# Weight chunks from the eighth on loaded by one DMA each instead of two

**Profile.** The page is one execution under the profiler, slowest core; times in us unless marked ns, Lnnn a source line. Parts: engine busy times, 40 slices in busy tenths (PEclk is TensorE's granted clock), DMA queues, the critical chain, the costliest instruction groups (busy, mean ns, idle before and its releaser), DMA issues.

```text
span 160.6 us, 1829 instructions; the slowest of 8 cores (156.2 to 161.2 us)
## 1 busy us (share of the span) xinstructions
PE 146.7 (91%) x564; PEld 94.7 (59%) x564; DVE 101.5 (63%) x179; ACT 65.4 (41%) x144; POOL 40.0 (25%) x48
## 2 busy tenths in 40 slices
PE   6899299999908999999999989999999999999992
PEld 5534146667607567768687757785456666655540
DVE  1064916696756399979396458463976868687511
ACT  3210427443255687584839997422301111101100
POOL 8300000000041926483623879700000000000000
PEclk9999959999995799999999999999999999999999
DMA  5999999986999999999999978663858000000001
GB/s 169 212 322 285 319 361 307 351 278 171 299 364 322 293 334 318 352 344 322 284 290 258 263 187 229 195 215 73 204 200 236 12 0 2 0 0 0 0 0 65
DMA packets 14021, 33.87 MB, mean 211 GB/s; under 512 B 1514, under 2 KB 6698, under 8 KB 14000
## 3 DMA queue, kind: packets, MB, share of 16 engines
q1 hardware_dynamic: 13868, 33.63, 68.3%
q10 hardware_dynamic: 144, 0.13, 0.2%
HBM read 33.32 MB, written 0.43 MB: 210 GB/s over the span
## 4 chain that ended last, share of the span: by engine, by line
PE 64%; DMA 17%; SPq 6%; DVE 4%; ACT 3%; issue 3%; POOL 1%; DVEq 0%; ACTq 0%
PE ps L809 27%; DMA raw<-in_wq 11%; PE ps L858 6%; DMA zt<-in_zt_s 6%; PE ps L829 5%; PE ps L822 5%; PE ps L835 5%; PE ps L870 5%; PE ps L930 4%; PE ps L912 3%; SPq L351 3%; ACT probs L441 2%; POOL probs L387 1%; SPq L328 1%; PE ps L1031 1%
## 5 line engine op out<-in xcount | busy, mean ns | idle before, releaser
L596 DVE TENSOR_TENSOR raw<-raw,ps 128x448 f32<-128x448 int32 (+1 forms) x46 | 28.4, 638 | 9.2 <-PE ps L858 9.0
L387 POOL TENSOR_SCALAR probs<-probs,recip 128x128 f32<-128x128 f32 x32 | 16.2, 524 | 60.1 <-DVE recip L669 60.1
L411 ACT CAST w_hi<-raw 128x1024 fp32r<-128x1024 f32 x26 | 26.4, 1045 | 9.8 <-DMA raw<-in_wq 6.5
L582 DVE TENSOR_TENSOR w_lo<-raw,w_hi 128x1024 fp32r<-128x1024 f32 x18 | 22.2, 1231 | 11.5 <-ACT w_hi L411 11.5
L809 PE MATMUL ps<-raw,xT 128*128 128x448 f32 x64 | 29.1, 540 | 0.1
L858 PE MATMUL ps<-scale_hl,pick 110*128 110x448 f32 (+1 forms) x46 | 27.2, 609 | 0.7 <-ACT sg L526 0.5
L375 POOL TENSOR_TENSOR w_lo<-raw,w_hi 128x1024 fp32r<-128x1024 f32 x8 | 19.3, 2410 | 3.3 <-ACT w_hi L411 3.1
L809 PE MATMUL ps<-raw,cT 128*128 128x512 f32 x24 | 14.7, 768 | 3.5 <-DMA raw<-in_wv 2.8
L809 PE MATMUL ps<-raw,xnT 128*128 128x512 f32 x32 | 16.3, 636 | 0.0
L809 PEld LDWEIGHTS ps<-raw,xT 128*128 128x128 f32 x64 | 12.1, 191 | 5.6 <-issue 4.7
L809 PE MATMUL ps<-raw,hT 128*128 128x512 f32 x28 | 13.8, 592 | 0.0
(11 more groups left out here) (107 smaller groups left out, 206.1 us busy)
## 6 DMA issues: line engine op xcount, KB each, us to landing
raw<-in_wq SPq DMA_DIRECT2D x16, 512.0 KB, 17.1
raw<-in_wo SPq DMA_DIRECT2D x16, 512.0 KB, 19.2
raw<-in_gate_w SPq DMA_DIRECT2D x8, 448.0 KB, 12.1
raw<-in_up_w SPq DMA_DIRECT2D x8, 448.0 KB, 10.4
raw<-in_down_w SPq DMA_DIRECT2D x6, 512.0 KB, 4.4
raw<-in_wk SPq DMA_DIRECT2D x4, 512.0 KB, 7.5
raw<-in_wv SPq DMA_DIRECT2D x4, 512.0 KB, 14.2
raw<-in_down_w SPq DMA_DIRECT2D x2, 256.0 KB, 3.1
```

The lines of the kernel that those rows point to most:

```text
L387: nc.gpsimd.tensor_scalar(probs[:, g % 2, h, :], probs[:, g % 2, h, :], recip[:, g % 2, h:h + 1], 1.0, ALU.mult, ALU.mult).then_inc(s_norm, 1)
L411: nc.scalar.copy(split_of(w_hi, p), raw_of(p)).then_inc(s_hi, 1)
L582: nc.vector.tensor_tensor(split_of(w_lo, p), raw_of(p), split_of(w_hi, p).bitcast(F32), ALU.subtract).then_inc(s_lo, 1)
L596: nc.vector.tensor_tensor(block, block.bitcast(I32), scale_bank(b), ALU.mult).then_inc(s_mul, 1)
```

**Starting point.**

- median of 3 runs: 162.76 us (162.27 to 179.06)
- the profiled execution's own time: 163.22 us
- span from first to last instruction, by core: 156.2 to 161.2 us
- TensorE busy: 146.7 us (91%)
- VectorE, ScalarE, GpSimd busy: 101.5, 65.4, 40.0 us
- DMA: 33.87 MB in 14,021 packets, mean 211 GB/s

**Reference program.**

```python
x = x + xattn(layernorm(x), ctx, ctx, mask, wq, wk, wv, wo)   # wq 512x4096, wk/wv 512x1024, wo 4096x512, rope on q and k
h = layernorm(x)
gate = silu(h @ ((gate_w - gate_z) * gate_s))                 # 512x1792
up = h @ ((up_w - up_z) * up_s)                               # 512x1792
x = x + (gate * up) @ ((down_w - down_z) * down_s)            # 1792x512
```

**Modification.** The first seven chunks (k, v, and three of q) are loaded in halves as before. From the eighth on each chunk is one DMA, counted on the first semaphore of its slot, and every reader of either half waits for that. It is issued when both halves of the slot's old chunk are free. The weights are laid out in HBM by whole chunks, so that a partition's four blocks are one run of 8 KB (q, o), and for `down` a tile's rows are ordered so as well.

```diff
+HALVED_CHUNKS = 7
@@ stream()
         c.number, c.slot, c.pieces = n, n % RAW_SLOTS, []
+        c.halved = n < HALVED_CHUNKS
@@ build()
+        def raw_of_chunk(c):
+            return raw[:, c.slot, 0:c.blocks, 0:c.width]
         def wait_raw(e, p):
-            e.wait_ge(s_raw[p.chunk.slot][p.half], 16 * (p.chunk.number // RAW_SLOTS + 1))
-        def source(p):
-            c, i = p.chunk, p.chunk.index
+            half = p.half if p.chunk.halved else 0
+            e.wait_ge(s_raw[p.chunk.slot][half], 16 * (p.chunk.number // RAW_SLOTS + 1))
+        def source(c):
+            i = c.index
             if c.kind == "down":
-                first = HID_TILES[i][0] + p.first
-                return io["down_w"][first:first + p.blocks].rearrange("r p n -> p r n")
-            return io[{"k": "wk", "v": "wv", "q": "wq", "o": "wo", "gate": "gate_w", "up": "up_w"}[c.kind]][i, p.half]
+                first, end = HID_TILES[i]
+                return io["down_w"][first * P:end * P].rearrange("(p r) n -> p r n", r=c.blocks)
+            if c.kind == "q":
+                i -= HALVED_QUERIES
+            return io[{"q": "wq", "o": "wo", "gate": "gate_w", "up": "up_w"}[c.kind]][i]
+        def half_source(p):
+            return io[{"k": "wk", "v": "wv", "q": "wq_first"}[p.chunk.kind]][p.chunk.index, p.half]
@@ sync
             for c in CHUNKS:
-                for p in c.pieces:
-                    if c.number >= RAW_SLOTS:
-                        for old in CHUNKS[c.number - RAW_SLOTS].pieces[p.half:p.half + 1]:
-                            if old.whole:
-                                sp.wait_ge(s_used, old.number + 1)
-                            else:
-                                wait_lo(sp, old)
-                    dst = raw_of(p).bitcast(I32) if c.kind in FFN_KINDS else raw_of(p)
-                    sp.dma_start(dst, source(p)).then_inc(s_raw[c.slot][p.half], 16)
+                if c.number >= RAW_SLOTS:
+                    for old in CHUNKS[c.number - RAW_SLOTS].pieces:
+                        if old.whole:
+                            sp.wait_ge(s_used, old.number + 1)
+                        else:
+                            wait_lo(sp, old)
+                if c.halved:
+                    for p in c.pieces:
+                        sp.dma_start(raw_of(p), half_source(p)).then_inc(s_raw[c.slot][p.half], 16)
+                else:
+                    dst = raw_of_chunk(c).bitcast(I32) if c.kind in FFN_KINDS else raw_of_chunk(c)
+                    sp.dma_start(dst, source(c)).then_inc(s_raw[c.slot][0], 16)
@@ host: layout of the weights
+def by_chunks(w, width):
+    k, n = w.shape
+    return np.ascontiguousarray(w.reshape(k // P, P, n // width, width).transpose(2, 1, 0, 3))
```

More of the change, by code:

```diff
@@ L120 @@
 CHUNK = {(c.kind, c.index): c for c in CHUNKS}
+HALVED_QUERIES = sum(c.kind == "q" and c.halved for c in CHUNKS)
 FFN_BLOCKS = [(p, i) for p in PIECES if p.chunk.kind in FFN_KINDS for i in range(p.blocks)]
@@ L1086, in by_pieces, with down_by_chunks @@
     return np.ascontiguousarray(w.reshape(k // P // PIECE, PIECE, P, n // width, width).transpose(3, 0, 2, 1, 4))
+def by_chunks(w, width):
+    k, n = w.shape
+    return np.ascontiguousarray(w.reshape(k // P, P, n // width, width).transpose(2, 1, 0, 3))
+def down_by_chunks(w):
+    tiles = w.reshape(FT, P, DM)
+    runs = [tiles[first:end].transpose(1, 0, 2).reshape((end - first) * P, DM) for first, end in HID_TILES]
+    return np.ascontiguousarray(np.concatenate(runs))
 def by_rows(gate_up, down):
@@ L1112 @@
         "wk": by_pieces(a["L0_xattn_wk"], GW), "wv": by_pieces(a["L0_xattn_wv"], GW),
-        "wq": by_pieces(a["L0_xattn_wq"], GW),
-        "wo": np.ascontiguousarray(
-            a["L0_xattn_wo"].reshape(GROUPS, HPG // PIECE, PIECE, P, DM).transpose(0, 1, 3, 2, 4)),
-        "gate_w": by_pieces(a["L0_ffn_gate_w"], FW), "up_w": by_pieces(a["L0_ffn_up_w"], FW),
-        "down_w": np.ascontiguousarray(a["L0_ffn_down_w"].reshape(FT, P, DM)),
+        "wq_first": by_pieces(a["L0_xattn_wq"][:, :HALVED_QUERIES * GW], GW),
+        "wq": by_chunks(a["L0_xattn_wq"][:, HALVED_QUERIES * GW:], GW),
+        "wo": np.ascontiguousarray(a["L0_xattn_wo"].reshape(GROUPS, HPG, P, DM).transpose(0, 2, 1, 3)),
+        "gate_w": by_chunks(a["L0_ffn_gate_w"], FW), "up_w": by_chunks(a["L0_ffn_up_w"], FW),
+        "down_w": down_by_chunks(a["L0_ffn_down_w"]),
         "scales": by_blocks(np.concatenate([gate, up], 2), a["L0_ffn_down_s"]),
```

**Outcome.** Slower: a run takes 1.0% more time than it did.

The changed kernel takes 164.4 us against 162.76 us (medians). The ratio is 1.0103, 95% interval [1.0053, 1.0153]; measured again on another occasion it was 1.0079 [1.0043, 1.0115]. So it is slower by 0.8 to 1.0%. Executions in which cores of a die ran at a clock near 0.83 (about 178 us, in the kernel before as in the others) are left out of the ratios, and of the times of the last two experiments.

What follows compares the result with a forecast made beforehand. The prediction took TensorE to set the end, its one long hole waiting for the ninth chunk. A landing 2.0 us later, less 0.3 for packets, plus 0.5 for the clock gave +2.2 us: 165.0 us, range 162.2 to 167.6.

Steps and rivals of the forecast that it cites:

- The bound and the chain: TensorE sets the end; its 3.80 us hole waits, through GpSimd and ScalarE's exponentials, for the cast of the ninth chunk.
- The later landing: Ninth chunk's cast waits for the whole chunk, whose second half lands at about 45.9 us, 2.0 us behind the first.
- The 0.3 us for 8 KB packets: DMA stream, at best 346 GB/s and near its limit: one MB in 8 KB packets wins back 0.3 us.
- The eighth chunk and the joint reloads: Eighth chunk's cast moves from 38.3 to about 41.0 us inside the hole; joint reloads' later start hides in the lead.
- The clock behind the hole: TensorE after its hole: about 0.5 us more for a longer hole, as the clock there already fell to 0.53.
- The sum: Whole kernel: 2.0 - 0.3 us, and about 0.5 us for the longer hole, make +2.2 us, or 165.0 us.

Runs made afterwards that it cites:

- the last two experiments: The changed kernel measured again, ratio 1.0079; and the changed kernel with 24 transposes of the identity in TensorE's hole, 162.19 us in one execution.

**Why the prediction was right, and where its sizes were off.**

The main cause of the outcome is the wait of one cast. ScalarE casts the first half of the ninth chunk (the fifth query chunk) ahead of the first group's exponentials. With the chunk loaded whole that cast waits for a second half that it doesn't need. The exponentials start 1.45 us later (43.97 to 45.42 us, mean of the cores) and so do the transposes of the first probabilities, with which TensorE's one long pause, the hole, ends (48.27 to 49.72 us). Loading this one chunk whole in the kernel before cost 1.03 us (166.49 beside 165.46 us, on another chip), keeping its two DMAs but waiting for both cost 1.11 us, and putting this one chunk back to halves in the changed kernel brought the time to that of before (165.50 beside 165.46 us). Single times of one kernel on that chip spread by about 3 us, so the weight lies on the spans and traces. The mean span of cores 0 to 3 was 162.6 us before, 163.8 us in the first two kernels and 162.6 us in the third; the transposes came at 49.24, 49.54 and 47.46 us in these three. The forecast range, 162.2 to 167.6 us, also held the time before, so that the time fell into it says little; these runs say more.

- **The bound and the chain: right.** The prediction said that TensorE is full from the first transposes on, that no cast waits for a transfer after 44 us, and that the hole ahead waits for the ninth chunk. With the exponentials put ahead of the cast in the changed kernel they start at 42.29 us on core 5 and the hole's end moves to 46.86 us, although the chunk is loaded whole.
- **The later landing: right in kind, somewhat too large.** The prediction put it at 2.0 us for the second half behind the first, less 0.3 us for larger packets, so 1.7 us. Measured are 1.45 us on the mean core, and 0.95 us when the changed kernel was profiled again. The two halves of the kernel before landed 1.9 us apart on the mean core (43.0 and 44.9 us; 1.5 to 2.4 by core, and 1.7 on core 7, where the second was issued at 28.0 and not at 28.3 us). The whole chunk landed at 44.5 us, and at 43.9 us the second time, so 0.4 or 0.9 us ahead of where the second half had been. On single cores the shift is far from the mean: the cast moved by 0.9 us on core 7, from which the term was read (43.97 to 44.85 us), and by 3.5 us on core 4.
- **The 0.3 us for 8 KB packets: neither shown nor refuted.** The 346 GB/s that the prediction took for the stream's best is not that: the page before has a slice at 361. The earlier landing has the forecast's direction, but it may come from the larger packets, from one issue in place of two, or from scatter. The joint wait with 4 KB packets and the whole chunk took the same time within the scatter of their runs (166.24 to 166.79 and 166.01 to 167.06 us), with the cast 0.30 us later on the mean core of the former (44.29 and 43.99 us). The Trainium skill, "DMA: Bandwidth & Descriptors", section "Rules for kernel authors", advises transfers of at least 1 MiB for the most bandwidth. Here the packets of the same bytes took the 16 engines 106.2 us where they had taken 108.3 us (mean of the cores), 2% less, and the kernel had no use for it: from 50 to 93 us the stream moved 310 GB/s where it had moved 317.
- **The eighth chunk and the joint reloads cost nothing: right, for a reason that was put wrong in one point.** The changed kernel with only the ninth chunk in halves runs as fast as before. And with TensorE's hole filled by transposes of the identity, all 25 chunks whole, the rest of the kernel takes 109.03 to 109.17 us on cores 4 to 7, the 109.05 to 109.09 us of the cores of before that kept their clock. The prediction had the eighth chunk's later cast inside the hole. It lies ahead of it: on core 7 TensorE waited 0.92 us for that cast at 41.58 us. This costs nothing, as the end of the long hole is set by the ninth chunk: the hole there was 3.38 us in place of 3.80 us.
- **The clock behind the hole: right in kind, undersized on the mean core.** The term was 0.5 us; the mean core lost 0.80 us. Before, four of eight cores kept the full clock of 2.4 GHz behind the hole (109.05 to 109.09 us to the end); the other four fell to 1.2 GHz for a while and took 110.79 to 111.97 us. After, all eight fell (110.49 to 111.66 us). With 24 transposes of the identity put into the hole, the stretch behind it had a clock of 1.00 on core 5 where it had 0.50 without. The Trainium skill says in "TensorE: Matmul & The Clock Gate", section "Why this matters for your kernels", that pauses between bursts of matmuls drop the engine to its low clock. These traces agree in that; which pauses do it is less clear, as said below.
- **The sum: +2.2 us forecast, +1.6 us measured** (162.76 to 164.4 us), and 0.8 to 1.0% by the two ratios. The step that missed is to read the terms on core 7, the slowest, and to add them to the time of the slowest core. In the profile before, cores 0 and 7 already paid for the low clock in full (111.95 and 111.97 us behind the hole) and core 7 had the latest data; so core 7 lost 0.9 us ahead of the hole's end, won 1.1 us behind it, and its span went from 161.2 to 161.0 us. The mean core did lose 2.25 us (158.5 to 160.75 us). That this is so near the forecast is luck: 0.25 us too much for the landing and 0.3 us too little for the clock cancel. The change mostly pulled the quick cores up to the slow ones: spans of 156.2 to 161.2 us became 159.6 to 161.3 us. The second measurement agrees: the mean core's span grew by 2.2 us (158.4 to 160.6 us), the slowest core's by 1.2 us (160.3 to 161.5 us, means over the executions).

**What to carry to other kernels.**

Before two loads are merged, look for a reader of the first half that stands ahead of other work in an engine's order: it pays the second half's landing, and everything queued behind it pays too. This stream, busy at 0.99 and ahead of its readers, gained no time from fewer, larger DMAs; where one chunk is critical, split that one. Where the time is the slowest core's, take spans, landing times and the clock from all cores: one core's rows may hold a worst case that the change leaves as it is.

**What the runs showed of the hardware.**

A hole of similar length may or may not cost the clock. In the kernel before, core 5 idled 3.34 us and stayed at 1.00, while core 1 with 3.75 us fell to the lower level, and in the changed kernel core 1 fell after 3.27 us and, in its second measurement, core 0 after 2.82 us. In the changed kernel with the ninth chunk in halves, cores 4 to 7 all idled 1.82 us: from 48 to 52 us the mean clock was 1.00 on cores 4 and 5, but 0.62 and 0.68 on cores 6 and 7. So the idle length alone doesn't decide it. With the hole filled none of cores 4 to 7 fell: all had 1.00 from 50 to 93 us.

On the chip on which single chunks were put whole or back to halves, the granted clock had a third value, 0.81. With the ninth chunk alone whole in the kernel before, core 5 showed this by stretch:

```profile
50.00:53.00 3.00, 3.00 (x8) 2.15 (x7) 1.51 (x4) 2.92 (x10) 0.48 (x2) 0.50 1.00 325
64.00:78.00 14.00, 14.00 (x60) 10.71 (x59) 10.35 (x14) 8.28 (x23) 6.47 (x6) 0.81 1.00 337
60.00:80.00 20.00, 20.00 (x87) 14.72 (x86) 14.49 (x22) 13.22 (x30) 10.71 (x14) 0.86 0.99 334
```

and in the changed kernel with the ninth chunk in halves:

```profile
60.00:80.00 20.00, 20.00 (x99) 15.04 (x98) 17.35 (x27) 12.10 (x30) 12.11 (x15) 1.00 1.00 332
```

TensorE was without a pause from 60 to 80 us in both. Behind the hole the first took 112.91 us on this core and the second 109.13 us, so this stretch makes part of the 4.2 us that the kernel with the whole chunk lost on cores 4 to 7: by an estimate from the row, 14 us at 0.81 in place of 1.00 are 2.7 us. All four of these cores had such a stretch of 14 or 15 us with the ninth chunk alone whole and with the joint wait; in the changed kernel with that chunk in halves, and in that with the exponentials first, only cores 6 and 7 had it. A fall to 0.50 isn't what brings it on: in the kernel with the exponentials first, core 4 fell (0.57 from 48 to 52 us) and had none, while core 6 kept 1.00 from 46 to 62 us and had 0.81 from 70 to 84 us. Neighbours (0 and 1, 2 and 3, and so on) had these stretches at the same times within 2 us. Behind 44 us cores 0 to 3 had 30 to 44 us of them in every kernel traced on that chip, which is most of what makes their mean of 0.92. Whether the late cast has a part in them was not tried and stays open.
